# Unread matmuls on TensorE in the two waits between attention and experts

**Profile.** How to read it: one execution, slowest core, us unless ns; L and a number is a source line. 1 busy time by engine, 2 the same in 40 slices (tenths; PEclk the granted TensorE clock), 3 DMA queues, 4 the chain that set the end, 5 groups by cost and what they waited for, 6 DMA issues and landing times.

```text
span 691.8 us, 9769 instructions
## 1 busy us (share of the span) xinstructions
PE 663.6 (96%) x3182; PEld 520.1 (75%) x3182; DVE 510.5 (74%) x1009; ACT 374.1 (54%) x467; POOL 61.3 (9%) x44
## 2 busy tenths in 40 slices
PE   5997999999999999999999979999999999999994
PEld 2546787787877888777887767888888888888873
DVE  0536599999898998989989848666666666666665
ACT  2465877767777677776666434434333333334332
POOL 0301111011110111101110114000000000000001
PEclk9999999999999999999999989999999999999998
DMA  6001100011010100011020000211111111111101
GB/s 243 0 1 32 61 31 32 32 61 32 32 32 30 62 32 32 0 31 32 32 64 3 9 1 23 62 53 53 45 45 45 45 45 48 55 48 45 45 23 62
DMA packets 22547, 28.77 MB, mean 42 GB/s; under 512 B 4720, under 2 KB 18928, under 8 KB 22512
## 3 DMA queue, kind: packets, MB, share of 16 engines
q1 hardware_dynamic: 22512, 28.32, 13.0%
HBM read 27.21 MB, written 1.11 MB: 41 GB/s over the span
## 4 chain that ended last, share of the span: by engine, by line
PE 92%; DVE 4%; issue 1%; DMA 1%; POOL 1%; ACT 1%; ACTq 0%; SPq 0%; DVEq 0%
PE psum_attn L1150 68%; PE psum_attn L1447 18%; PE psum_attn L1190 4%; DMA prob_sum<-in_xT 1%; POOL q_rinv L448 1%; PE psum_attn L1208 1%; PE psum_attn L1474 0%; DVE q_sum L739 0%; DVE prob_sum L1137 0%; DVE stats L984 0%; DVE x_lo L1032 0%; ACT v_all L655 0%; DVE q_square L1089 0%; DVE v_all L1085 0%; PE psum_attn L1520 0%
## 5 line engine op out<-in xcount | busy, mean ns | idle before, releaser
L689 ACT ACTIVATE capped<-psum_attn,b 128x1024 f32<-128x1024 f32 x44 | 49.1, 1115 | 145.0 <-PE psum_attn L1150 145.0
L1021 DVE TENSOR_TENSOR qT_lo<-prob,qT_hi 128x1024 fp32r<-128x1024 f32 x44 | 53.9, 1225 | 78.1 <-ACT qT_hi L700 78.1
L1150 PE MATMUL psum_attn<-prob,v_all 128*128 128x512 f32 (+3 forms) x324 | 108.9, 467 | 0.0
L1150 PE MATMUL psum_attn<-x_hi,wq_hi 128*128 128x512 f32 x244 | 100.9, 413 | 4.6 <-DVE x_lo L1032 4.6
L538 ACT ACTIVATE capped<-psum_attn 128x1024 f32<-128x1024 f32 (+1 forms) x80 | 75.2, 940 | 55.4 <-PE psum_attn L1150 55.2
L1150 PE MATMUL psum_attn<-x_lo,wq_hi 128*128 128x512 f32 x244 | 96.1, 394 | 0.0
L1150 PE MATMUL psum_attn<-x_hi,wq_lo 128*128 128x512 f32 x244 | 95.8, 392 | 0.0
L558 ACT ACTIVATE prob<-capped 128x1024 f32<-128x1024 f32 (+1 forms) x80 | 77.4, 968 | 13.8 <-DVE capped L796 13.8
L1447 PE MATMUL psum_attn<-qT_hi,wq_hi 128*128 128x512 f32 x188 | 74.3, 395 | 0.6 <-DVE qT_lo L1021 0.6
L1447 PE MATMUL psum_attn<-qT_lo,wq_hi 128*128 128x512 f32 x188 | 74.3, 395 | 0.0
L1447 PE MATMUL psum_attn<-qT_hi,wq_lo 128*128 128x512 f32 x188 | 74.0, 394 | 0.0
(11 more groups left out here) (145 smaller groups left out, 1160.4 us busy)
## 6 DMA issues: line engine op xcount, KB each, us to landing
wq_raw<-in_w SPq DMA_DIRECT2D x95, 128.0 KB, 2.1
rinv_all<-rinv SPq DMA_DIRECT2D x14, 512.0 KB, 3.6
wq_raw<-in_wq SPq DMA_DIRECT2D x4, 512.0 KB, 3.4
wo_raw<-in_wo SPq DMA_DIRECT2D x4, 512.0 KB, 3.3
capped<-in_wkv SPq DMA_DIRECT2D x2, 512.0 KB, 5.9
prob_sum<-in_xT SPq DMA_DIRECT2D x2, 512.0 KB, 7.3
res<-in_x SPq DMA_DIRECT2D x1, 1024.0 KB, 10.5
out_x<-v_all SPq DMA_DIRECT2D x2, 512.0 KB, 3.3
```

Source lines behind the costliest of these rows:

```text
L689: nc.scalar.activation(hidden[:, s, :], slot[s], ACT.Relu, bias=bias).then_inc(relu_done.sem, 1)
L1021: nc.vector.tensor_tensor(h_lo[:, s, :], gated[:, s, :], f32(h_hi[:, s, :]), ALU.subtract).then_inc(h_split.sem, 1)
L1150: mm = nc.tensor.matmul(out, stationary, moving, start=first and j == 0, stop=final and j == len(passes) - 1, skip_group_check=True)
```

**Timings so far.**

| | before |
|---|---|
| timed runs | 695.91 us median of 3 (692.61 to 697.28) |
| profiled execution | 693.76 us, span 691.8 us |
| TensorE matmul busy | 663.6 us, 96% |
| VectorE busy | 510.5 us, 74% |
| ScalarE busy | 374.1 us, 54% |
| chain of waits that ended last | TensorE 92%, VectorE 4% |
| mean granted TensorE clock of the execution | 0.991 |

**Reference program.**

```python
# attention: 16 heads of 128, 4 key/value heads, causal, scores capped
q, k = rmsnorm(x @ wq.T, q_gamma), rmsnorm(x @ wk.T, k_gamma)
attn = 50 * tanh(q @ k.T * 128**-0.5 / 50)          # above the diagonal: -inf
x1 = layernorm(x + (softmax(attn) @ v) @ wo.T)
# experts: 2 shared and 32 routed, hidden width 176
shared = mean over 2 of (relu(x1 @ sw1 + sb1) @ sw2 + sb2)
p, i = top_k(softmax(x1 @ router_w + router_b), 6)   # p divided by its sum
routed = sum over 32 of gate * (relu(x1 @ rw1 + rb1) @ rw2 + rb2)
out = layernorm(x1 + shared + routed)
```

**Change tried.** A helper issues a number of fp32r matmuls of 128 by 128 weights against 512 columns, on data left in two buffers by attention. Each one starts its accumulation anew in the bank `o_ps[1]`, and nothing reads what they write. Eleven are issued behind the first `turn_x1` and six behind the second. No semaphore, wait or other instruction is changed.

```diff
+            def run_idle(out, count):
+
+                for _ in range(count):
+                    accumulate(out, ((kT_hi[:, 0, 0:P], qT_hi[:, 0, 0:QB]),))
+
             turn_x1(0)
+            run_idle(o_ps[1], 11)
 
             pe.wait_ge(x1_split.sem, x1_split.value(0, DC - 1))
             pe.wait_ge(w1_split.sem, w1_split.value(0, 0))
...
             up_half(1, 0)
             route(0)
             turn_x1(1)
+            run_idle(o_ps[1], 6)
             pe.wait_ge(x1_split.sem, x1_split.value(0, 2 * DC - 1))
             up_half(0, 1).then_inc(upped.sem, 1)
```

**Forecast.** The prediction took the expert stage to be bound by TensorE, with the work behind the first group in order on it. It summed 695.91 - 1.35 to about 694.5 us, range 691.2 to 697.2 us.

**After the run.** New time over old: 0.9959, so close to no change.

| | before | after |
|---|---|---|
| median of 12 executions each | 693.87 us (692.42 to 697.93) | 691.81 us (690.63 to 692.79) |
| ratio, with its 95% interval | | 0.9959 (0.9941 to 0.9978) |
| span of the profiled execution | 691.8 us | 689.9 us |
| matmuls on TensorE | 3182 | 3199 |
| mean granted clock, profiled execution | 0.991 | 0.995 |

The kernel is faster by 0.41%, which is 2.8 us of 693.87 us (1.5 to 4.1 us by the interval). The medians differ by 2.06 us and the ratio by more, because 4 of the 12 executions of the kernel before lie above 695 us and none of the changed one does. The forecast was 1.35 us.

A forecast was written before the change was run, and what follows sets the result against it.

The forecast's parts named there:

- the first wait: TensorE's 3.06 us standstill after its first eight transposes, until VectorE has x1's low half; granted clock falls to 0.50.
- the saving: Twelve 512-column matmuls behind the first wait take 2.90 instead of 4.25 us; 1.35 us reaches the end.
- the second run of six: Six matmuls, about 1.45 us, in the second wait; claimed to bring nothing, the group behind already taking 2.90 us.
- the second wait: TensorE's 1.58 us wait for turned x1 before 415.66 us; the clock was taken as full after it.
- The first term: Group of twelve matmuls behind the first wait, at full clock if the eleven hold it: 4.25 - 2.90 = 1.35 us saved.
- The feared way to the slow side: Everything moves earlier, clock lost one group later; six overrun by about 0.7 us, next group loses 1.35 us: about 696.6 us.

**Why the prediction was right in its mechanism and half the size.**

Main cause: the unread 512-column matmuls keep TensorE's granted clock at 1.00 (2.4 GHz) through both waits, where in the kernel before it falls to 0.50 (1.2 GHz) in one of them or in both, differently from execution to execution. In one trace of the kernel before, only the twelve matmuls behind the first wait were slowed, to 4.25 us instead of 2.9; in a second trace of the same kernel both groups were, to 5.29 and 4.16 us, about 4.0 us lost in all with the routing between them. With the matmuls in both waits the groups took 2.87 and 2.86 us (2.86 and 2.88 us in a second trace), and 24 executions on two occasions lay between 690.6 and 692.9 us. The ratio was 0.9959 (0.9941 to 0.9978), or 2.8 us, which lies between the two traced losses; how many executions lose how much was not counted.

- That the first wait costs the clock, and that eleven matmuls fit into it and hold it: right. The group behind it went from 4.25 to 2.87 us, and its start was not delayed (4.36 us after the transposes in both).
- That the saving reaches the end because all that follows hangs on this group in TensorE's order: right. The traces stand 1.97 us apart by the second group, of which 0.59 us is an earlier start, and 1.9 us apart at the end.
- That the second run of six should bring nothing, "since the clock was full after that wait in any case": wrong, and this is the step that failed. It took one execution for all. With the eleven alone, the clock fell in the second wait and the group behind it took 5.28 us; that kernel's ratio was 0.9971 (0.995 to 0.9991). With the six alone the ratio was 0.9983 (0.9965 to 1.0001), and none of twelve executions was above 695 us, where 16 of 35 of the kernel before were.
- The first term was undersized for the same reason: 1.35 us is the loss of the traced execution, and the same wait cost 2.4 us in another (5.29 - 2.9) and nothing in a run with only the six (2.88 us). Against the 19 of 35 executions of the kernel before that were below 695 us, the change gains 1.5 us in the mean, near the forecast; against all 35, 3.0 us.
- The feared way to the slow side, the clock lost one group later behind the light routing matmuls and transposes because all moves earlier: it did not come with the six in place, as the second group took 2.86 us. With the six left out the second group did lose the clock, and it cost 2.4 us rather than the 1.35 us feared. But that all moves earlier is not shown to be the reason, as the kernel before, in which nothing moved, lost the clock there too in one of its two traces. The second run guards a wait that could lose the clock all along.
- The time of 691.81 us lay inside the range of 691.2 to 697.2 us, but by luck more than by the sum: the starting point of 695.91 us was a median of three, where twelve executions gave 693.87 us, and the saving was twice the one forecast.

The spread agrees with the Trainium skill: TensorE: Matmul & The Clock Gate, section "Part 1: The HAM clock gate", says that the activity window by which the gate is set is free-running and is not reset when a kernel starts, so the point of change varies from run to run. Read that way, one trace of the loss is a sample and not the value. No run here shows the monitor itself.

What stays open: how often each wait loses the clock, as only two traces of the kernel before were taken, and whether lighter work could hold it. With 32-column matmuls sized to fit both waits the ratio was 0.999 (0.997 to 1.0009), so extra instructions in the waits are not enough for the gain; yet in the one trace of that kernel both groups ran at full clock, and a late transfer of weights cost it 1.7 us. With fifty 32-column records in the first wait the clock fell while TensorE was busy throughout. Untouched by the change, and not priced, is a third loss: in all eight traces the clock is at 0.50 for about 3 us ahead of the first wait (in 400-402 us in the first trace of either kernel), behind 24 matmul records of one column near the end of attention.

**What to carry to other kernels.**

Where TensorE waits a few microseconds between full stretches, look at the granted clock in the wait and behind it, and price the wait by the group behind it at either clock (here 2.9 against up to 5.3 us), not only by its idle time. Take the mean clock and the time of many executions before trusting the one trace: two groups of times with two mean clocks (0.991 at 693.4 us, 0.983 at 697.0 us here) say that the trace shows one of several cases. The mean clock doesn't say where the loss is: the trace with the six alone, both groups at full clock, has 0.991 like the first trace of the kernel before, which lost one of them, as it has another stretch at 0.50 in 64-66 us. Fill every wait of the chain, with full-width matmuls that end just inside it: filling the first alone left the loss behind the second (5.28 us in the trace with the eleven alone).

**What the runs showed of the hardware that was not expected.**

- The clock can fall in a wait as short as 1.57 us when 32-column routing matmuls and transposes precede it: it was 0.88 in 412-413 us and 0.50 from 413 us on in the kernel with the eleven alone. The same wait with the same work ahead of it kept the clock in the first trace of the kernel before.
- The clock can fall while TensorE is busy without a gap: with fifty 32-column matmul records in a row it was 1.00 in 406-407 us and 0.50 in 408-409 us.
- Once at 0.50 the clock stays there though the work is dense again: through twelve 512-column matmuls, 5.28 and 5.29 us, in two traces, and for part of such a group, 4.25 and 4.16 us, in two other stretches.
